# Later weights loaded in pieces during the pairs, and a reordered prologue, in a gated delta-rule and local-attention kernel on eight cores

## What was changed

Five things change. The loads of the later stages (c: feed-forward weights, now with the rotary tables and their scales; d: the attention layers' weights) are cut into 29 pieces of at most 256 KB, and SyncE issues one after each level's products, from the fourth level of pair 0 on. The prologue gets 8 and 14 products whose result nobody reads. In stage_b the products for beta go behind the first three projections, and two one-element activations load the Sigmoid and Sqrt tables. The gate's product and sigmoid move to the last pair, the product in place of one unread product. GpSimd's preparation of the rotary tables, before in one go ahead of pair 2, is done behind pairs 3 to 6.

```diff
@@ stage_a, tensor
             turn(pX, x, x_turned)
+            keep_busy(8)          # matmul(pS[:, 0:C], ident, ident)
             pe.wait_ge(normed, 1)
...
             nc.tensor.matmul(pG[0:R, :], u1_w[:, :], xnT[:, 0, :], start=True, stop=True).then_inc(u1_mm, 1)
+            keep_busy(14)
@@ stage_b, sync
+                turn = LEVELS // 2
                 for stage in "cd":
                     for dst, src in wts[stage + "_list"]:
+                        b, l = divmod(turn, LEVELS)
+                        sp.wait_ge(lvl_mm.sem, lvl_mm.at(0, b, l + 1))
                         sp.dma_start(dst, src).then_inc(wts[stage + "_in"], 16)
+                        turn += 1
@@ stage_b, tensor
-                    if b == 1:
-
-                        pe.wait_ge(gate_done, 1)
...
                 if more:
                     prep_a(b + 1)
                 else:
-                    keep_busy(pj, T)
+                    nc.tensor.matmul(gate_bank, u2_w[:, :], g1, start=True, stop=True).then_inc(gate_mm, 1)
...
                 else:
+                    pe.wait_ge(gate_done, 1)
                     keep_busy(pj, T)
...
-            for c in range(NC):
-                mm = nc.tensor.matmul(beta_bank[:, c * H:(c + 1) * H], hT[:, 0, tile(c)], beta_w[:, :], start=True, stop=True)
-            mm.then_inc(beta_mm, 1)
-            nc.tensor.matmul(gate_bank, u2_w[:, :], g1, start=True, stop=True).then_inc(gate_mm, 1)
             pe.wait_ge(wts["b_in"], 16 * wts["b_loads"])
             prep_k(0)
             prep_q(0)
             prep_a(0)
+            for c in range(NC):
+                mm = nc.tensor.matmul(beta_bank[:, c * H:(c + 1) * H], hT[:, 0, tile(c)], beta_w[:, :], start=True, stop=True)
+            mm.then_inc(beta_mm, 1)
             prep_ssq(0)
@@ stage_b, scalar
                 if more:
                     read_a(b + 1)
+                else:
+                    act.wait_ge(gate_mm, 1)
+                    nc.scalar.activation(gateT[:, 0, :], gate_bank, ACT.Sigmoid, bias=u2_b[:, :]).then_inc(gate_done, 1)
...
-            act.wait_ge(beta_sum, 1)
-            nc.scalar.activation(bs[:, :, :], bz[:, :, :], ACT.Sigmoid).then_inc(beta_sig, 1)
-            act.wait_ge(gate_mm, 1)
-            nc.scalar.activation(gateT[:, 0, :], gate_bank, ACT.Sigmoid, bias=u2_b[:, :]).then_inc(gate_done, 1)
+            nc.scalar.activation(early[:, 0:1], keep["rms_eps"][:, :], ACT.Sigmoid)
             square_k(0)
             copy_k(0)
             read_q(0)
             read_a(0)
+            act.wait_ge(beta_sum, 1)
+            nc.scalar.activation(bs[:, :, :], bz[:, :, :], ACT.Sigmoid).then_inc(beta_sig, 1)
+
+            nc.scalar.activation(early[:, 1:2], keep["rms_eps"][:, :], ACT.Sqrt)
             read_ssq(0)
@@ stage_b, gpsimd
-            pool.wait_ge(wts["d_in"], 16 * wts["d_loads"])
-            for lw in wts["layers"]:
-                for c in range(NCF):
+            step(2)
+
+            pool.wait_ge(wts["c_in"], 16 * wts["c_loads"])
+            for b in range(3, HP):
+                step(b)
+                for layer, c in {3: ((0, 0), (0, 1)), 4: ((0, 2), (1, 0)), 5: ((1, 1),), 6: ((1, 2),)}.get(b, ()):
+                    lw = wts["layers"][layer]
                     nc.gpsimd.tensor_tensor(lw["tcos"][:, c], lw["tcos"][:, c], lw["sc"][:, :, :], ALU.mult)
...
-            for b in range(2, HP):
-                step(b)
@@ load_weights, per layer: pieces, and the tables go from d to c
-        d_loads += [(lw["wqkv"][:, :, :], io["wqkv"][layer].rearrange("d (i n) -> d i n", i=3)),
+        d_loads += [*((lw["wqkv"][:, i, :], io["wqkv"][layer][:, i * INNER:(i + 1) * INNER]) for i in range(3)),
...
-                    (lw["w1"][:, :, :], io["w1"][layer].rearrange("d (i n) -> d i n", i=2)),
+                    *((lw["w1"][:, i, :], io["w1"][layer][:, i * HID:(i + 1) * HID]) for i in range(2)),
...
-                    (lw["tcos"][:, :, :, :], io["tcos"]), (lw["tsin"][:, :, :, :], io["tsin"]),
+        c_loads += [(lw["tcos"][:, :, :, :], io["tcos"]), (lw["tsin"][:, :, :, :], io["tsin"]),
                     (lw["sc"][:, 0, :], row(io["q_scale"][layer])), (lw["sc"][:, 1, :], row(io["k_scale"][layer]))]
```

More of the change, by code:

```diff
@@ L178, in stage_a @@
         g1 = tiles["g1"][0:R, :]
-        pX, pN, pR, pG = ps("pX"), ps("pN"), ps("pR"), ps("pG")
+        pX, pN, pR, pG, pS = ps("pX"), ps("pN"), ps("pR"), ps("pG"), ps("pS")
         x_in, ident_in, columns_in = sem("x_in"), sem("ident_in"), sem("columns_in")
@@ L205, in turn, with keep_busy @@
                 mm.then_inc(done, 1)
+            def keep_busy(count):
+                for _ in range(count):
+                    nc.tensor.matmul(pS[:, 0:C], ident[:, :], ident[:, :], start=True, stop=True)
             pe.wait_ge(ident_in, 16)
@@ L309, in stage_b @@
         bz, bs = sb("bz", [P, NC, H]), sb("bs", [P, NC, H])
+        early = sb("early", [P, 2])
         names = ("sqb", "qs", "kr2", "al", "ka", "kq", "tot", "totc", "nrm", "nre", "rn", "bk", "bk2", "bv", "em", "ysb", "td", "tT",
@@ L322, in stage_b @@
         bb_bank = lv[:, 1, :]
-        beta_bank, gate_bank = cu, xo[:, 0, :]
+        beta_bank, gate_bank = cu, pj[:, :]
         scaled_wo, beta_mm, gate_mm, beta_sum, beta_sig, beta_done, gate_done, gated = (
@@ L2139, in _ @@
                 nc.gpsimd.memset(x1s[:, TF:], 0.0)
+                pool.wait_ge(wts["d_in"], 16 * wts["d_loads"])
                 nc.gpsimd.tensor_copy(flags[:, :], wts["layers"][0]["mask"][:, :])
@@ L2196, in load_weights @@
         w["layers"].append(lw)
-        d_loads += [(lw["wqkv"][:, :, :], io["wqkv"][layer].rearrange("d (i n) -> d i n", i=3)),
+        d_loads += [*((lw["wqkv"][:, i, :], io["wqkv"][layer][:, i * INNER:(i + 1) * INNER]) for i in range(3)),
                     (lw["wo"][:, :, :], io["wo"][layer].rearrange("(m p) d -> p m d", p=P)),
-                    (lw["w1"][:, :, :], io["w1"][layer].rearrange("d (i n) -> d i n", i=2)),
+                    *((lw["w1"][:, i, :], io["w1"][layer][:, i * HID:(i + 1) * HID]) for i in range(2)),
                     (lw["w2"][:, 0:2, :], io["w2"][layer][0:256].rearrange("(m p) d -> p m d", p=P)),
-                    (lw["w2"][0:HM[2], 2, :], io["w2"][layer][256:HID]),
-                    (lw["tcos"][:, :, :, :], io["tcos"]), (lw["tsin"][:, :, :, :], io["tsin"]),
+                    (lw["w2"][0:HM[2], 2, :], io["w2"][layer][256:HID])]
+        c_loads += [(lw["tcos"][:, :, :, :], io["tcos"]), (lw["tsin"][:, :, :, :], io["tsin"]),
                     (lw["sc"][:, 0, :], row(io["q_scale"][layer])), (lw["sc"][:, 1, :], row(io["k_scale"][layer]))]
```

## The program it belongs to

```python
# stage 1: gated delta rule, 16 heads of 64, per head a 64x64 state
h = silu(depthwise_conv(rmsnorm(x) * norm_w) + conv_b)
q, k, v = h @ q_w, h @ k_w, h @ v_w            # q, k divided by their norms
alpha = sigmoid(h @ alpha_w + alpha_b)         # per channel
beta = sigmoid(h @ beta_w + beta_b)            # per head
def step(s, inp):                              # over the tokens
    s = s * alpha_t
    s = s + beta_t * k_t (v_t - k_t s)
    out = s q_t
gate = sigmoid(silu(x @ u1_w + u1_b) @ u2_w + u2_b)
y = x + (rmsnorm(out) * head_norm_w) @ out_w * gate
y = y + silu(rmsnorm(y) @ ff_w1) * (rmsnorm(y) @ ff_w3) @ ff_w2
# stage 2: two layers of local attention (window 64, rotary tables cos, sin)
# and a gated feed-forward, weights wqkv, wo, w1, w2 per layer
```

## Where the time went without the edit

| what | value |
|---|---|
| time, median of 3 runs | 409.06 us (409.05 to 409.26) |
| the profiled execution | 408.24 us |
| its span on the slowest core (core 0) | 406.5 us |
| spans of the 8 cores | 399.7 to 406.5 us |
| TensorE busy | 359.0 us, 88% of the span |
| VectorE, ScalarE, GpSimd busy | 66%, 40%, 39% |
| DMA packets | 10.76 MB |

### Profiler output for the unedited kernel

One profiled execution on the slowest core, in us unless ns is written; L12 is line 12 of the kernel. 1 busy time (PEld: TensorE's weight loads), 2 busy tenths in 40 slices (PEclk: granted clock), 3 DMA queues, 4 the chain that ended last, 5 costly groups with the idle time before them and its releaser, 6 DMA issues. The chain is left out here.

```text
span 406.5 us, 15307 instructions; the slowest of 8 cores (399.7 to 406.5 us)
## 1 busy us (share of the span) xinstructions
PE 359.0 (88%) x6616; PEld 278.5 (69%) x6616; DVE 267.6 (66%) x575; ACT 164.1 (40%) x342; POOL 158.1 (39%) x229
## 2 busy tenths in 40 slices
PE   2767999989999999999999989989998698887985
PEld 1335877967968968868878867864874576646764
DVE  4345687788797787886985985645248663397633
ACT  3542425325334344335235212321234664545742
POOL 1415767497546466375384293300102100021020
PEclk9786899999999999999999999987899899999999
DMA  6886000000000000000000000000001010010100
GB/s 169 247 233 193 7 2 5 3 2 3 3 3 3 5 3 4 3 2 3 3 3 4 4 3 3 2 4 0 2 0 26 2 28 2 1 28 0 29 2 19
DMA packets 8726, 10.76 MB, mean 26 GB/s; under 512 B 1194, under 2 KB 6740, under 8 KB 8660
## 3 DMA queue, kind: packets, MB, share of 16 engines
q1 hardware_dynamic: 8660, 9.79, 8.9%
HBM read 8.53 MB, written 0.20 MB: 21 GB/s over the span
## 5 line engine op out<-in xcount | busy, mean ns | idle before, releaser
L471 PE MATMUL b_wk<-b_td,b_em 64*64 64x64 f32 x1280 | 46.9, 221 | 4.1 <-DVE b_em L1023 3.7
L852 ACT ACTIVATE b_ysb<-b_wk 128x512 f32<-128x512 f32 x40 | 23.9, 598 | 61.4 <-PE b_wk L471 61.4
L471 PEld LDWEIGHTS b_wk<-b_td,b_em 64*64 64x64 f32 x1280 | 41.7, 135 | 7.4 <-DVE b_em L1023 6.2
L1300 POOL TENSOR_TENSOR b_mt<-b_mt,b_em 128x192 f32<-128x192 f32 x48 | 39.5, 823 | 15.3 <-DVE b_em L1023 15.1
L454 PE MATMUL b_lv<-b_kq,b_kr 64*64 64x64 f32 x1536 | 37.8, 229 | 5.0 <-issue 4.4
L1314 POOL TENSOR_TENSOR b_kr<-b_kr,b_tot 128x256 f32<-128x256 f32 x40 | 26.4, 661 | 33.3 <-PE b_lv L454 33.3
L488 PE MATMUL b_wk<-b_ysb,b_tT 64*64 64x64 f32 x1024 | 39.1, 224 | 0.0
L454 PEld LDWEIGHTS b_lv<-b_kq,b_kr 64*64 64x64 f32 x1536 | 31.0, 138 | 10.8 <-issue 7.6
L2146 POOL TENSOR_TENSOR d_qx<-d_qx,d_qc 128x512 f32<-128x512 f32 x6 | 7.6, 1273 | 76.6 <-DVE d_qx L1991 76.6
L1023 DVE TENSOR_TENSOR b_em<-b_lv,w_masks 128x512 f32<-128x512 f32 x48 | 32.5, 677 | 5.4 <-PE b_lv L454 5.2
L488 PEld LDWEIGHTS b_wk<-b_ysb,b_tT 64*64 64x64 f32 x1024 | 34.7, 137 | 1.8 <-ACT b_ysb L852 0.8
(11 more groups left out here) (307 smaller groups left out, 837.7 us busy)
## 6 DMA issues: line engine op xcount, KB each, us to landing
w_wqkv<-in_wqkv_dram SPq DMA_DIRECT2D x2, 768.0 KB
d_vs<-d_vs SPq DMA_DIRECT2D x8, 130.0 KB, 2.4
w_ff<-in_ff_w_dram SPq DMA_DIRECT2D x3, 256.0 KB, 4.4
w_w<-in_w_dram SPq DMA_DIRECT2D x2, 341.0 KB
w_wv<-in_v_w_dram SPq DMA_DIRECT2D x1, 512.0 KB, 6.8
w_wo<-in_out_w_dram SPq DMA_DIRECT2D x1, 512.0 KB, 10.7
w_awo<-in_wo_dram SPq DMA_DIRECT2D x2, 256.0 KB
w_wqka<-in_k_w_dram SPq DMA_DIRECT2D x1, 448.0 KB, 6.6
```

The lines of the kernel that those rows point to most:

```text
L471: mm = nc.tensor.matmul(wk[r, h, cols(c)], em[r, e_slot(l, h), cols(c)], td[b % 2][r, h, cols(c)], start=True, stop=True)
L852: nc.scalar.activation(ysb[:, :, :], wk[:, :, 0:TC], ACT.Copy).then_inc(y_copy.sem, 1)
L1300: nc.gpsimd.tensor_tensor(v, v, halves(em, (e_slot(l, 0) + 1) * TC + Q, n, True, TC - Q, [2 * TC, 2]), ALU.add).then_inc(mt_up.sem, 1)
```

## Forecast, written ahead of the run

The prediction took a serial chain through TensorE, ScalarE and the norms to set the time at the delta stage's start. Its terms, −3.3 −2.3 +0.5 −0.3 = −5.4, gave 403.7 us, range 400.5 to 407.3.

## On the chip

Run time went down by 1.7%.

The kernel after takes 402.05 us (median; 401.95 to 402.24) against 409.06 us before: a ratio of 0.9831, 95% interval 0.9813 to 0.9848, so it is 1.7% faster, or 7.0 us. Its profiled execution took 401.98 us, with 394.2 to 400.2 us of span on the eight cores; core 4 is the slowest in it, where it was core 0. In some executions of these kernels the cores of one die ran at a lower clock and the time was longer; times and ratios here leave those executions out.

The account below looks back on a forecast made before the run.

Parts of the forecast that it names:

- the head: Start of the delta stage: key product first and root of the sums 3.8 us earlier, net about 3.3 us gained.
- the stall in pair 0: Pair 0: TensorE's 2.04 us standstill, instructions late behind weights, should mostly go; about 2.3 us gained with the clock.
- GpSimd's tables: Rotary table preparation leaves pair 2 and falls into GpSimd's idle time: 0.3 us gained.
- ScalarE's chain: Delta stage opening: table load from 15.4, pair 0's reads and sigmoid, beta's sigmoid, Sqrt load; root at about 21.6 us.
- the price of the unread products: Before the delta stage: fourteen quarter-width products, 3.6 us from 12.55, end at 16.2, holding its opening by up to 0.7 us.
- The gate in the last pair: Last pair: gate's sigmoid with table load delays a copy by about 0.8 us; perhaps 0.5 reaches the end.
- The strongest counter-case: Weight pieces over six pairs each delay instructions: five 2.04 us stalls against 3.3 gained, about 416 us; slower given 0.08.

## Review

### Why the prediction was right, and which of its steps missed

The forecast was 403.7 us (400.5 to 407.3), faster; measured were 402.05. The direction and the causes held, but the head, the stall in pair 0 and GpSimd's tables were each worth more between the slowest cores than forecast, and the clock in the later stages, of which the forecast said nothing, took part of the surplus back on the slowest core.

**The main cause.** The larger part of the gain is made before the first level of pair 0: the head, from the first operation on the tokens to the keys of pair 0, went from 25.42 to 21.27 us in the median of the cores, −4.15 us. Without the 22 unread products alone it is 23.77 us, with beta's and the gate's work put back to the front alone 22.94 us: 2.5 us come from the clock at which the first products run, 1.7 us from the order of work. The second cause is pair 0, where spreading the loads removes a stall: with the loads issued in one burst the pair takes 26.21 us in the median and up to 29.12, with the loads paced 23.95.

**The head was forecast at −3.3 us, measured −4.15.** The forecast had the root of the sums of squares 3.8 us earlier, at 21.6 us, and took off 0.5 for the unread products. On core 0 the root started at 21.27 us, but the tokens came 0.52 us later in that execution: counted from the first operation on them it came 4.65 us earlier (16.69 against 21.34). Two terms were mis-sized. ScalarE's chain from the stage's opening to the root was taken as the sum of its durations, 6.2 us; it took 5.41, where the durations add up to 6.09, as most of its activations start about 0.1 us before the end of the one ahead. And the price of the unread products, "hold the stage's opening by up to 0.7 us", was not paid. The fourteen ahead of the barrier took 3.39 us, near the 3.6 forecast, and end at 15.60 us, but a GpSimd memset in the same block ends at 15.55, and the stage opens 0.3 us behind that memset on all eight cores, before and after. A barrier must be priced by its last engine, not by the engine that gets more work. Against these, 0.43 us is given back behind the root (4.66 us from the root to the keys of pair 0 on core 0, where it was 4.23). On core 4 TensorE's granted clock is 1.00 up to 19 us, 0.80 up to 22.2 and 0.50, the lower of its two levels, from there to 31 us. The unread products move the clock's fall out of the projections; they don't remove it.

**The unread products did more than hold the clock up.** The forecast said that they keep it up over TensorE's gap ahead of the stage. That fits core 0, on which it was read, though not from 8.90 us on, as the table of stretches has it: the core's first clock record is a rise at 12.2 us, and the gate's first product in the prologue took 1.75 us ahead of it. On five of the eight cores before, the clock was not up even in the gap: that product took 1.97 us, and the first clock record is a rise at 21.7 to 24.6 us. With the unread products it took 1.04 us on all eight cores, without them 1.88 to 1.97. So the eight early ones, which stand ahead of that product, brought the clock up; the fourteen later ones stand in the gap. How much each group is worth alone is not shown.

**The stall in pair 0 was forecast at −2.3 us.** The reading, instructions that arrive late behind the weights, is borne out: with the burst put back, a packet of the instruction queue moves at 36.2 us instead of 33.1, TensorE stops in the middle of a group of 32 products for 2.61 us, and its granted clock in the two stretches of 5 us from there is 0.69 and 0.62. All eight cores stop at this product, and go on 2.3 to 2.7 us behind their packet. The Trainium skill, page "Runtime: NRT & Kernel Launch", section "Instruction fetch mechanics", says that each engine's sequencer fetches its instructions through a DMA queue of its own in blocks of 16 KiB, and that the cost of a block is mostly hidden. The trace agrees on the block: 53 packets and 0.87 MB on the instruction queue make 16 KB each. It agrees on the hiding with the loads paced, where pair 0 has no such stop; at 305 GB/s of weight loads 2.61 us were left in the open. The size was read from one core. Before the change five of the eight cores had this stall at all, of 0.22 to 2.96 us, so the median of the cores gained 1.14 us. Core 0, with 2.04 us, was also the slowest core of that execution, and the slowest core decides: against the slowest core after, the pair gave 3.2 us (27.16 to 23.95). That the burst put back costs 2.26 us in the median, close to the forecast 2.3, is chance, as there all eight cores have the stall.

**GpSimd's tables were forecast at −0.3 us and gave −1.0.** The step compared pair 2 with pair 3, both of the kernel before (29.37 and 29.10), as if all pairs had to be equal. Without the lump pair 2 takes 28.55 us: it is shorter than pair 3 by itself. Together with pair 1 (28.25 to 27.98) and 0.06 given back in each of pairs 3 and 4 that is −1.0; the lump put back behind pair 2 cost +0.95 and +0.11 in the same places.

**The gate in the last pair was forecast at +0.5 us and cost 0.44** (32.80 to 33.24), by the mechanism named: a table load of 1.28 us and a sigmoid of 0.69 us ahead of a copy of the chain. With the gate back at the front the last pair was 32.80 again.

**The strongest counter-case, stalls from the pieces over six pairs, hardly came.** The longest "issue" stall in pairs 1 to 6 on the eight cores of the kernel after is 0.46 us, in pair 1 on core 5, which lengthened that pair from 27.97 to 28.59 us. Something like it is there in small: the stop ends 2.4 us behind an instruction packet, which moved at 68.76 us, as a load of 32 KB in packets of 256 bytes (66.65 to 68.79 us) was ending. In two kernels with a part undone single cores had such stops of up to 0.74 us and of 1.18 us, also in pair 1.

**What the forecast didn't hold: the clock in the later stages.** The sum for the median of the cores up to the last pair is −5.8 us, but the time of the kernel is that of its slowest core, and the stages behind take one of two lengths, core by core: attention layer 0 takes 48.14 us or about 49.7, the last layer 50.3 or 51.9, the tail of the delta rule 15.9 or 18.3. The change doesn't touch their code. Timeline of TensorE in layer 0, kernel after, core 0:

```profile
312.07 0.49 PE L1714 MATMUL d_pb<-ident,d_qc 128*128 128x128 f32 x2 [2.27 <-DVE d_qx L2005]
312.39 0.39 PE L1714 MATMUL d_pb<-ident,d_qx 128*128 128x128 f32 x2
```

and core 1:

```profile
313.00 0.79 PE L1714 MATMUL d_pb<-ident,d_qc 128*128 128x128 f32 x2 [2.27 <-DVE d_qx L2005]
313.58 0.63 PE L1714 MATMUL d_pb<-ident,d_qx 128*128 128x128 f32 x2
```

with these stretches of core 0 and, behind it, core 1:

```profile
310.00:314.00 4.00, 1.93 (x16) 1.86 (x16) 2.58 (x6) 3.10 (x9) 0.00 (x0) 1.00 0.00 0
```

```profile
310.00:314.00 4.00, 1.73 (x14) 1.12 (x7) 3.25 (x6) 3.42 (x8) 0.63 (x1) 0.85 0.00 0
314.00:318.00 4.00, 4.00 (x50) 3.71 (x49) 1.02 (x2) 0.61 (x2) 0.00 (x0) 0.72 0.02 4
```

Behind the same 2.27 us of idle time the products take 0.39 us on one core and 0.63 on the other, at a granted clock of 1.00 and of 0.72 to 0.85. In the profiled execution before two of eight cores had the long layer 0, in the one after six. In one execution of each of four kernels that leave out one part of the change it was five or six. Whether the change shifts the odds, or one execution of the kernel before is too few to tell, stays open. On the slowest core after, the last layer took 1.7 us more than on the slowest core before, so this part worked against the gain.

### What to carry to other kernels

A few unread products in a gap of TensorE can be worth more than the reordering beside them, if a serial chain of products follows (2.5 us against 1.7 here); they cost nothing here, as another engine held the barrier. Clock records can begin late in a trace: where a stretch reads 1.00 and the products take twice as long as elsewhere, the durations decide. Weight loads that nobody needs for a long time don't belong in a burst while an instruction stream of thousands of small products runs: spread them, and look for idle time put down to "issue" in the middle of a group of equal instructions, with packets of the instruction queue beside it. Work of an idle-looking engine should be put where its wait is longest: GpSimd waited 5.2 us at the start of pair 3, and still 3.2 to 4.2 us at the starts of pairs 4 to 7 behind a third or a sixth of the tables, which cost almost nothing there; all of them at once cost 1.0 us.

### What was unexpected of the hardware

An instruction packet of 16 KB was needed about 2.5 us ahead: wherever TensorE stopped for one in pair 0, it went on 2.3 to 2.7 us behind the start of the packet's record (eight cores with the loads in a burst, five in the kernel before), though the packet itself took 0.9 to 1.6 us on its DMA engine. And a stall can cost more than its length: with the burst, a core that stood still for 2.10 us and then had a granted clock of 0.85 and 0.80 took 28.36 us for pair 0, and one that stood still for 2.06 us and kept 1.00 took 26.25. Why the clock fell on three of the eight cores and not on the others stays open.
